# One more head of lag between the transposed shares and their product with the tokens

## The chip, the cores and the metric

The kernel runs on one core of a Trainium2 chip. Its engines are TensorE (PE in the profile, its weight loads PEld), VectorE (DVE), ScalarE (ACT), GpSimd (POOL) and SyncE (SP), which here only issues transfers. The metric is the device time of one execution in microseconds, as the median of several.

## The reference, cut to what matters

A small language model over 4 sequences of 512 tokens, 128 features wide, in float32:

```python
h = embed(x)                                    # tokens, times, pitches, velocities, durations
h = h + causal_attention(layernorm(h))          # layer 0: 8 heads of 128
x = layernorm(h)                                # feed-forward with weights mixed per sequence b:
h = h + gain * layernorm(x + W2 relu(W1 x)) + offset   # W = W_0 + sum_e g[b, e] * TV_W[e], 8 experts,
                                                # g = mean over tokens of a small gate network
h = h + attention(layernorm(h))                 # layer 1: 8 heads of 64, no mask
h = h + moe(layernorm(h))                       # 64 experts 128 -> 256 -> 128, gelu, best 42 of 64 per token
# one head of attention, with x the normed tokens of a sequence:
#   P = softmax(x M_h x^T);  y += (P x) N_h     with M_h = Wq Wk^T, N_h = Wv Wu
```

In the kernel each head uses the products M_h and N_h of its matrices.

## The kernel before, in words

Everything lies transposed: 128 features on the partitions, 2048 tokens along the row. Products that need float32's precision are made of three matmuls on rounded halves: with a = a_hi + a_lo, `three` (lines 173 to 177) issues hi*hi, hi*lo and lo*hi. ScalarE writes a high half by copying a bank to `float32r`, VectorE writes the low half as the difference.

There are 64 heads in a row (`NH`): 8 for each of 4 sequences in layer 0 (n = 0 to 31), then the same in layer 1. Every engine has its own program, which calls `step(n)` for each n; inside a step it works on head n (scores and exponentials) and on earlier heads. Order on an engine is the order written; between engines there are counting semaphores. For head n:

- `query(n)` (TensorE, bank 0; halves QHI on ScalarE, line 604, and QLO on VectorE, line 1004);
- `scores(n, k)` for four blocks of 128 queries (lines 1354 to 1361; banks 1 and 2 in turn; in layer 0 a block sees only 512, 384, 256 or 128 tokens, with a mask added by line 1356). `scores(n, k)` waits for exponential k-2, as it uses its bank;
- `top(k)` (VectorE, line 1014): the negative maximum; `exps(k)` (ScalarE, line 614): the exponential with its sum; `over` (VectorE, line 1027): the reciprocals of the sums, for blocks 0 and 1 together, then 2, then 3;
- `shares_of(n)` (GpSimd, line 395) multiplies exponentials by reciprocals, four times;
- `turn(m, k)` (TensorE, line 1374) transposes shares into banks 3 and 4 in turn. In layer 1 it waits for all four of GpSimd's operations;
- `part(k)`: high halves PTHI on ScalarE (line 623), low halves PTLO on VectorE (line 1021), in two buffers each, by k % 2;
- `mix(m, k)` (TensorE, through `three`): the transposed shares times the sequence's tokens, summed over k in bank 6; it waits for the low half of k;
- bank 6 is copied into halves OHI (ScalarE, line 647) and OLO (VectorE, line 1031), and `project(p)` adds the head's part of the result in bank 7. After a sequence's eighth head VectorE adds bank 7 to the residual (line 1047, `y_add`).

In step n before the change, TensorE works on the scores of head n, transposes and products of head n-1, and the projection of head n-2.

Each step has three places, "a", "b" and "c", at which `beside(n, at)` puts side work: for each sequence the feed-forward, which starts one sequence behind (`start_of(b) = H * (b + 1)`, its parts by the offsets in `FFN`): mean, variance and `spread` of the norms (the inverse root is found by GpSimd in twelve small operations, `root`), the gate, eight `modulate` operations on VectorE (line 875, in offsets 6a to 8a, three in each of two heads and two in the third) that mix the 1029 columns of weights, `up` and `down`; in layer 1 the router of the experts (`ROUTER`: logits, softmaxes, `drop`, `share`, then `turned` and `first`). `tokens(bb)` transposes the next sequence's tokens, `heads(p)` makes the matrices of two heads of layer 1. Side work shares bank 5 in the order of `PLACES`: who writes it waits until the last reader (`side_read`) is done.

After the last head come the last sequence's router and the loop over 64 experts (`rise`, `fall`, `weigh`), to the end of the kernel. All arrays lie at fixed offsets in two arenas, `FA` (float32) and `RA` (float32r).

Of the kernel before, what the change touches and what calls it, by code (L numbers as in the profile page):

```python
# [6 lines left out]
F32 = mybir.dt.float32  # L7
# [10 lines left out]
H = 8  # L18
# [23 lines left out]
def vocabulary_tower(nc, tok, consts, rows, cols, emb, vel_w2t, a0, gfc1t, gfc2t, gfc2b, ffn, a1, rw, rb, ew, eb2,  # L42
                     comb_dram, out):
    ctx = ExitStack()
    with ctx:
# [15 lines left out]
        FA = sb("arena_f32", [128, 21064], F32)  # L61
        RA = sb("arena_f32r", [128, 18688], F32R)
# [14 lines left out]
        RW_ = fa(20032, R_ALL)  # L77
        V2T = FA[0:64, 20032 + R_ALL:20032 + R_ALL + 128]
# [3 lines left out]
        TAB = fa(17965, 768)  # L82
        PH = fa(18733, 384)
        KQ = fa(19117, 384)
        VE = fa(19501, 128)
        VH = fa(19629, 40)
        VSQ = fa(19669, 128)
# [4 lines left out]
        WL = fa(4608, 4096).rearrange("p (w c) -> p w c", w=4)  # L92
# [5 lines left out]
        PTHI = [ra(13312 + 1024 * i, 512) for i in range(2)]  # L98
        PTLO = [ra(13824 + 1024 * i, 512) for i in range(2)]
# [6 lines left out]
        TV = fa(8704, 9 * P0).rearrange("p (e c) -> p e c", e=9)  # L106
        WM = fa(20032, P0)
        H1F = [fa(at, 512) for at in (17965, 18477)]
        GF1 = fa(18989, 128)
        GF2 = fa(19117, 8)  # L110
        GF2B = fa(19125, 8)
        GMB = fa(19133, 128)
# [11 lines left out]
        CB = [fa(8704 + 2048 * i, 2048) for i in range(2)]  # L124
        CT = FA[0:E, 12800:12800 + T]
        LG = fa(14848, 1024).rearrange("p (c e) -> p c e", c=16)
        PR = fa(15872, 1024).rearrange("p (c e) -> p c e", c=16)
        CW = fa(16896, 1024).rearrange("p (c e) -> p c e", c=16)
        LW = fa(18944, 16 * (E + PADS)).rearrange("p (c e) -> p c e", c=16)
        RWT = fa(7684, E)  # L130
        RBT = fa(7748, E)
        EB2 = FA[0:E, 7812:7812 + 128]
# [37 lines left out]
        cbd = [sem(f"ld_comb{i}") for i in range(2)]  # L170
        block = ctx.enter_context(nc.Block())
# [79 lines left out]
        def _(sp):  # L251
# [6 lines left out]
            sp.dma_start(WL, a0).then_inc(ld["a0"], 16)  # L258
# [21 lines left out]
            for e in range(NW):  # L280
                weights(e, e)
# [151 lines left out]
        def _(act):  # L433
# [125 lines left out]
            def beside(n, at):  # L559
                for bb in range(1, 2 * B):  # L560
                    if (n, at) == (H * bb - 1, "a"):
                        tokens(bb)
# [1014 lines left out]
```

## Time and profile before

| | before |
|---|---|
| median of three runs | 1456.8 us (1454.31 to 1457.86) |
| profiled execution | 1457.37 us |
| its span | 1455.6 us |
| TensorE busy | 1368.6 us, 94% of the span |
| VectorE | 1201.5 us, 83% |
| ScalarE | 1002.6 us, 69% |
| GpSimd | 670.8 us, 46% |
| mean granted clock of TensorE | 0.977 of 2.4 GHz |

The span is the time from the first to the last instruction in the profile; the profiled execution's time is measured around it. Busy is the time in which an engine has an instruction in work; matmuls overlap, and their ends are modelled, so the spacing of their starts says more than their length. By time the kernel falls into the start (to about 46 us), layer 0's heads (to about 380), layer 1's (to about 706), the last router (to about 740) and the experts.

### The profile page before, as it was taken

Reading aid. Unit: us, or ns where it says so; the run is one execution under the profiler, and the core shown is the slowest. Engines: PE = TensorE matmul, PEld = TensorE weight load, DVE = VectorE, ACT = ScalarE, POOL = GpSimd, SP = SyncE. Lnnn points to the kernel's source line nnn. Section 1 sums busy time; section 2 is a strip of 40 time slices with the busy share of each in tenths; the row PEclk is TensorE's granted clock in tenths of the full one; section 3 lists DMA queues with packets and bytes.
Section 4 is the critical chain, followed back from the end, with each engine's and each line's share of the span. In section 5 each row is a group of like instructions: output and inputs, shape, how many; then the busy total and the mean of one; then the engine's idle time right before and its main releaser. Section 6 shows DMA issues by size and latency. Waiting matters only on the chain.

```text
span 1455.6 us, 20129 instructions
## 1 busy us (share of the span) xinstructions
PE 1368.6 (94%) x6566; PEld 1086.2 (75%) x6566; DVE 1201.5 (83%) x1752; ACT 1002.6 (69%) x1603; POOL 670.8 (46%) x748
## 2 busy tenths in 40 slices
PE   5899889898989999899699999999999999999998
PEld 4688677776767777677468888888888888888886
DVE  5577858778687777877479999999999999999998
ACT  5566556655656666666457777777777777777776
POOL 0334345545555545343424554455455545545550
PEclk9899999999999999999789999999999999999999
DMA  6100000000000000000023322332332233223331
GB/s 242 29 1 1 1 0 1 2 1 1 20 14 0 1 1 1 1 1 1 1 79 131 122 109 109 139 113 108 114 138 108 108 125 128 108 108 133 120 137 58
DMA packets 21706, 95.15 MB, mean 65 GB/s; under 512 B 2960, under 2 KB 3472, under 8 KB 13200
## 3 DMA queue, kind: packets, MB, share of 16 engines
q1 hardware_dynamic: 21648, 94.42, 17.6%
q8 instruction: 32, 0.52, 0.1%
q14 instruction: 26, 0.21, 0.0%
HBM read 92.83 MB, written 1.57 MB: 65 GB/s over the span
## 4 chain that ended last, share of the span: by engine, by line
PE 76%; DVE 13%; ACT 6%; issue 2%; POOL 2%; DMA 0%; DVEq 0%; ACTq 0%
PE banks L175 21%; PE banks L177 20%; PE banks L176 20%; PE banks L1374 3%; DVE arena_f32r L1021 3%; DVE arena_f L875 3%; DVE small L1014 2%; PE banks L1358 2%; PE banks L1361 2%; PE banks L1354 2%; ACT arena_f32r L623 1%; DVE arena_f32r L1031 1%; ACT arena_f L614 1%; PE banks L1204 1%; ACT arena_f32r L647 1%
## 5 line engine op out<-in xcount | busy, mean ns | idle before, releaser
L1089 DVE TENSOR_TENSOR arena_f<-arena_f 128x1024 f32<-128x1024 f32 x256 | 351.6, 1374 | 28.9 <-DMA arena_f<-comb 13.0
L175 PE MATMUL banks<-arena_f32r 128*128 128x512 f32 (+3 forms) x848 | 342.6, 404 | 34.5 <-DVE arena_f32r L1021 31.0
L395 POOL TENSOR_TENSOR arena_f<-arena_f,small 128x512 f32<-128x512 f32 (+3 forms) x256 | 227.0, 905 | 314.0 <-DVE small L1027 314.0
L1085 DVE TENSOR_TENSOR arena_f32r<-arena_f,arena_f32r 128x1024 fp32r<-128x1024 f32 x256 | 346.4, 1353 | 15.2 <-ACT arena_f32r L664 14.4
L688 ACT ACTIVATE arena_f<-banks,arena_f 128x1024 f32<-128x1024 f32 x252 | 282.4, 1121 | 82.0 <-PE banks L177 82.0
L177 PE MATMUL banks<-arena_f32r 128*128 128x512 f32 (+3 forms) x848 | 327.0, 386 | 0.0
L176 PE MATMUL banks<-arena_f32r 128*128 128x512 f32 (+3 forms) x848 | 326.6, 385 | 0.0
L409 POOL TENSOR_TENSOR arena_f32r<-arena_f,constants 128x256 fp32r<-128x256 f32 x128 | 168.6, 1317 | 342.0 <-DMA arena_f<-in_ew 312.3
L664 ACT ACTIVATE arena_f32r<-arena_f 128x1024 fp32r<-128x1024 f32 x256 | 272.9, 1066 | 77.0 <-PE banks L177 75.3
L175 PE MATMUL banks<-normed_hi,arena_f32r 128*128 128x512 f32 x596 | 241.0, 404 | 5.7 <-ACT arena_f L669 5.7
L177 PE MATMUL banks<-normed_hi,arena_f32r 128*128 128x512 f32 x596 | 238.0, 399 | 0.0
L176 PE MATMUL banks<-normed_lo,arena_f32r 128*128 128x512 f32 x596 | 237.8, 399 | 0.0
L175 PEld LDWEIGHTS banks<-arena_f32r 128*128 128x128 f32 x848 | 160.9, 190 | 95.4 <-DVE arena_f32r L1021 42.5
L614 ACT ACTIVATE arena_f<-banks,small 128x512 f32<-128x512 f32 (+3 forms) x256 | 155.2, 609 | 81.7 <-DVE small L1014 81.7
L412 POOL TENSOR_TENSOR arena_f32r<-arena_f,arena_f32r 128x256 fp32r<-128x256 f32 x128 | 191.5, 1496 | 10.0
L1021 DVE TENSOR_TENSOR arena_f32r<-banks,arena_f32r 128x512 fp32r<-128x512 f32 (+3 forms) x256 | 146.7, 584 | 52.6 <-ACT arena_f32r L623 51.6
L623 ACT ACTIVATE arena_f32r<-banks 128x512 fp32r<-128x512 f32 (+3 forms) x256 | 126.9, 517 | 84.3 <-PE banks L1374 83.9
L177 PEld LDWEIGHTS banks<-arena_f32r 128*128 128x128 f32 x848 | 160.5, 189 | 31.8
L176 PEld LDWEIGHTS banks<-arena_f32r 128*128 128x128 f32 x848 | 161.2, 190 | 29.1 <-issue 1.0
L1014 DVE TENSOR_REDUCE small<-banks 128x1 f32<-128x512 f32 (+3 forms) x256 | 146.6, 583 | 35.9 <-PE banks L1361 35.4
L175 PEld LDWEIGHTS banks<-normed_hi,arena_f32r 128*128 128x128 f32 x596 | 113.5, 190 | 31.3 <-ACT arena_f L669 6.5
L177 PEld LDWEIGHTS banks<-normed_hi,arena_f32r 128*128 128x128 f32 x596 | 113.1, 190 | 27.6
(180 smaller groups left out, 1638.6 us busy)
## 6 DMA issues: line engine op xcount, KB each, us to landing
arena_f<-comb SPq DMA_DIRECT2D x63, 1024.0 KB, 4.7
arena_f<-in_ew SPq DMA_DIRECT2D x64, 257.0 KB, 2.7
arena_f<-in_ffn SPq DMA_DIRECT2D x1, 4630.5 KB, 21.2
arena_f<-in_a SPq DMA_DIRECT2D x1, 2048.0 KB, 10.3
arena_f<-in_tok SPq DMA_DIRECT2D x1, 1024.0 KB, 4.9
arena_f<-in_a SPq DMA_DIRECT2D x1, 1024.0 KB, 8.1
out<-residual SPq DMA_DIRECT2D x2, 512.0 KB, 2.6
comb<-arena_f SPq DMA_DIRECT2D x1, 512.0 KB, 4.2
```

The lines of the kernel that those rows point to most:

```text
L175: pe.matmul(o, w_hi, x_hi, start=start, stop=False, **kw)
L176: pe.matmul(o, w_hi, x_lo, start=False, stop=False, **kw)
L177: return pe.matmul(o, w_lo, x_hi, start=False, stop=stop, **kw)
L395: P.tensor_tensor(PB[i][:, k, 0:w], PB[i][:, k, 0:w], RDEN[:, 4 * i + k:4 * i + k + 1].to_broadcast([128, w]), ALU.mult)\
L412: P.tensor_tensor(WLO[i][:, c], WRAW[i][:, c], WHI[i][:, c].bitcast(F32), ALU.subtract)\
L614: A(PB[i][:, k, 0:w], bank(SBANK[k])[:, 0:w], ACT.Exp, bias=NMAX[:, 4 * i + k:4 * i + k + 1], accum_out=DEN[:, 4 * i + k:4 * i + k + 1]).t ...
L664: A(HHI[k % 2], HG[k % 4], ACT.Copy).then_inc(s["hh"], 1)
L688: g = A(HG[k % 4], bank(4 + 2 * (k % 2), 2), ACT.Gelu, bias=WRAW[i][:, 512 + k // 2:513 + k // 2])
L1014: V.tensor_reduce(NMAX[:, 4 * i + k:4 * i + k + 1], bank(SBANK[k])[:, 0:w], AX.X, ALU.max, negate=True).then_inc(s["nmax"], 1)
L1021: V.tensor_tensor(PTLO[k % 2][:, lo:512], bank(3 + k % 2)[:, lo:512], PTHI[k % 2][:, lo:512].bitcast(F32), ALU.subtract).then_inc(s["pt_lo ...
L1085: V.tensor_tensor(HLO[k % 2], HG[k % 4], HHI[k % 2].bitcast(F32), ALU.subtract).then_inc(s["hl"], 1)
L1089: V.tensor_tensor(HG[k % 4], HG[k % 4], CB[i][:, 1024 * (k % 2):1024 * (k % 2) + 1024], ALU.mult)\
```

## The change

TensorE's products with the tokens move one head back. In step n it now works on the scores of head n, the transposes of head n-1, the products of head n-2 and the projection of head n-3, and the order inside the step is another on TensorE, ScalarE and VectorE. PTHI and PTLO have four buffers, one per k. `step` runs to one or two n more at the end. With that:

- side work starts two heads later (`start_of`), `tokens(bb)` two heads earlier, the four `heads(p)` at other places;
- ScalarE copies the product (OHI) ahead of the last exponential; VectorE takes `over(0, 2)` ahead of `part(1)`, `over(3, 4)` ahead of place c, and the query ahead of place a;
- the float32 arena shrinks by 1792 columns and the float32r arena grows by 2048, so that nearly all offsets shift; layer 1's matrices come in pairs of heads into two small buffers (`WP`), four transfers instead of one; the feed-forward's weights are loaded after the head matrices are made, and the first experts' weights after `heads(3)`.

```diff
-        WL = fa(4608, 4096).rearrange("p (w c) -> p w c", w=4)
+        WL = fa(6656, 4096).rearrange("p (w c) -> p w c", w=4)
+        WP = [FA[0:DH1, 4608 + 1024 * i:5632 + 1024 * i].rearrange("p (w c) -> p w c", w=4) for i in range(2)]
-        PTHI = [ra(13312 + 1024 * i, 512) for i in range(2)]
-        PTLO = [ra(13824 + 1024 * i, 512) for i in range(2)]
+        PTHI = [ra(at, 512) for at in (13312, 14336, 18688, 19712)]
+        PTLO = [ra(at, 512) for at in (13824, 14848, 19200, 20224)]
-        CB = [fa(8704 + 2048 * i, 2048) for i in range(2)]
+        CB = [fa(6668 + 2048 * i, 2048) for i in range(2)]
...
-        HEADS = {0: (28, "b"), 1: (30, "b"), 2: (32, "a"), 3: (36, "b")}
+        HEADS = {0: (30, "b"), 1: (32, "b"), 2: (33, "a"), 3: (34, "c")}
-            return H * (b + 1)
+            return H * (b + 1) + 2
-        PLACES = [((H * bb - 1, "a"), ("tokens", bb)) for bb in range(2 * B)]
+        PLACES = [((H * bb - 3, "a"), ("tokens", bb)) for bb in range(2 * B)]
...
 # ScalarE, step(n)
-                    if 4 * m + k >= 2:
-                        act.wait_ge(s["av"], 4 * m + k - 1)
-                    A(PTHI[k % 2][:, lo:512], bank(3 + k % 2)[:, lo:512], ACT.Copy).then_inc(s["pt_hi"], 1)
+                    if m:
+                        act.wait_ge(s["av"], 4 * m + k - 3)
+                    A(PTHI[k][:, lo:512], bank(3 + k % 2)[:, lo:512], ACT.Copy).then_inc(s["pt_hi"], 1)
```

The order of a step after the change, in the code's names (m is the head):

```text
TensorE: scores(n,0) scores(n,1) mix(n-2,0) turn(n-1,0) mix(n-2,1) turn(n-1,1) query(n+1) scores(n,2) [a]
         mix(n-2,2) turn(n-1,2) scores(n,3) [b] mix(n-2,3) turn(n-1,3) project(n-3) [c]
ScalarE: exps(0) part(0) exps(1) part(1) query(n+1) [a] part(2) exps(2) [b] OHI(n-2) exps(3) part(3) [c]
VectorE: top(0) part(n-2,3) y_add top(1) part(n-1,0) over(0,2) part(n-1,1) query(n+1) [a]
         top(2) part(n-1,2) over(2,3) [b] top(3) OLO(n-2) over(3,4) [c]
```

and before it, in layer 1:

```text
TensorE: scores(n,0) scores(n,1) turn(n-1,0) turn(n-1,1) project(n-2) [a] scores(n,2) mix(n-1,0) turn(n-1,2)
         mix(n-1,1) [b] turn(n-1,3) scores(n,3) query(n+1) [c] mix(n-1,2) mix(n-1,3)
ScalarE: exps(0) part(0) part(1) exps(1) [a] part(2) exps(2) [b] part(3) query(n+1) exps(3) OHI(n-1) [c]
VectorE: OLO(n-2) top(0) top(1) part(0) part(1) y_add [a] top(2) over(0,2) part(2) [b]
         over(2,3) top(3) part(3) query(n+1) [c] over(3,4)
```

## Rows read from the trace of the kernel before

**Rows 1.** Stretches: length, busy us of each engine (instructions), TensorE's granted clock, DMA share, GB/s

```profile
384.00:700.00 316.00, 293.25 (x1508) 226.95 (x1508) 239.58 (x558) 197.73 (x467) 148.84 (x210) 0.99 0.01 5
740.00:1455.00 715.00, 710.11 (x3049) 573.12 (x3048) 671.82 (x511) 553.19 (x506) 347.17 (x240) 1.00 0.31 115
```

**Rows 2.** TensorE's waits, 60 to 700 us: total us, times, longest

```profile
PE banks L175 <- DVE arena_f32r L1021: 30.2, 38, 2.3
PE banks L1374 <- POOL arena_f L395: 6.4, 8, 1.7
PE banks L1219 <- POOL small L332: 5.6, 4, 2.4
```

**Rows 3.** Instructions by time, a head of layer 0: start, length, [idle before]

```profile
91.50 0.60 ACT L604 ACTIVATE arena_f32r<-banks 128x512 fp32r<-128x512 f32 x1 [0.40 <-PE banks L177]
...
98.53 0.60 ACT L604 ACTIVATE arena_f32r<-banks 128x512 fp32r<-128x512 f32 x1 [0.39 <-PE banks L177]
```

**Rows 4.** Instructions by time, heads of layer 1

```profile
564.92 0.47 PE L175 MATMUL banks<-arena_f32r 128*128 128x512 f32 x1 [0.34 <-DVE arena_f32r L1021]
...
565.23 0.40 PE L176 MATMUL banks<-arena_f32r 128*128 128x512 f32 x1
...
565.46 0.39 PE L177 MATMUL banks<-arena_f32r 128*128 128x512 f32 x1
...
569.31 0.60 ACT L604 ACTIVATE arena_f32r<-banks 128x512 fp32r<-128x512 f32 x1 [0.81 <-PE banks L177]
...
578.99 0.60 ACT L604 ACTIVATE arena_f32r<-banks 128x512 fp32r<-128x512 f32 x1 [0.78 <-PE banks L177]
```

**Rows 5.** Instructions by time, layer 1: two in a row, and an exponential

```profile
555.60 2.04 POOL L395 TENSOR_TENSOR arena_f<-arena_f,small 128x512 f32<-128x512 f32 x2 [4.36 <-DVE small L1027]
...
562.07 1.28 DVE L1014 TENSOR_REDUCE small<-banks 128x1 f32<-128x512 f32 x2
...
579.48 0.68 ACT L614 ACTIVATE arena_f<-banks,small 128x512 f32<-128x512 f32 x1
580.05 0.20 ACT L614 ACTIVATION_READ_ACCUMULATOR arena_f<-banks,small 128x1 f32 x1
```

**Rows 6.** Mixing heads by time; the L875 row is minimum/median/maximum ns

```profile
154.39 0.68 DVE L1014 TENSOR_REDUCE small<-banks 128x1 f32<-128x512 f32 x1
...
157.82 3.38 POOL L395 TENSOR_TENSOR arena_f<-arena_f,small 128x512 f32<-128x512 f32 x3 [4.43 <-DVE small L1027]
...
166.44 0.69 DVE L818 TENSOR_TENSOR arena_f32r<-banks,arena_f32r 128x512 fp32r<-128x512 f32 x1 [0.90 <-ACT arena_f32r L493]
...
175.04 0.69 DVE L1014 TENSOR_REDUCE small<-banks 128x1 f32<-128x512 f32 x1 [0.18 <-PE banks L1361]
...
417.49 0.59 ACT L604 ACTIVATE arena_f32r<-banks 128x512 fp32r<-128x512 f32 x1
...
457.23 0.60 ACT L604 ACTIVATE arena_f32r<-banks 128x512 fp32r<-128x512 f32 x1 [0.81 <-PE banks L177]
...
L875 DVE SCALAR_TENSOR_TENSOR arena_f<-arena_f,small x32: 1276/1284/2109, 156.0 to 441.1; 128x1029 f32<-128x1029 f32 x32
```

**Rows 7.** The first heads: a matmul by time, and a stretch

```profile
49.71 0.58 PE L1354 MATMUL banks<-normed_hi,arena_f32r 128*128 128x256 f32 x1 [1.32 <-ACT arena_f L614]
...
50.00:55.00 5.00, 4.31 (x15) 3.00 (x15) 1.61 (x6) 1.74 (x7) 2.80 (x4) 0.50 0.00 0
```

**Rows 8.** The last heads, instructions by time

```profile
679.76 0.61 DVE L926 MAX8 small<-arena_f 128x8 f32<-128x66 f32 x4
...
693.69 0.39 PE L1361 MATMUL banks<-normed_hi,arena_f32r 128*128 128x512 f32 x1
...
706.50 0.69 DVE L1047 TENSOR_TENSOR residual<-banks,residual 128x512 f32<-128x512 f32 x1 [1.05 <-PE banks L177]
```

**Rows 9.** The page's costliest group: count, busy us, mean ns, idle before

```profile
L1089 DVE TENSOR_TENSOR arena_f<-arena_f 128x1024 f32<-128x1024 f32 x256 | 351.6, 1374 | 28.9 <-DMA arena_f<-comb 13.0
```

More of the change, by code:

```diff
@@ L606, in step @@
             def step(n):
-                first, second = n < NH, 1 <= n <= NH
+                first, second, third = n < NH, 1 <= n <= NH, 2 <= n <= NH + 1
                 m = n - 1
@@ L627, in step @@
                     part(0)
-                    part(1)
-                if first and layer(n) == 0:
-                    exps(0)
                 if first:
                     exps(1)
+                if second:
+                    part(1)
+                if n + 1 < NH:
+                    query(n + 1)
                 beside(n, "a")
@@ L638, in step @@
                 beside(n, "b")
-                if second:
-                    part(3)
-                if n + 1 < NH:
-                    query(n + 1)
+                if third:
+                    p = n - 2
+                    act.wait_ge(s["av"], 4 * p + 4)
+                    A(OHI[p % 2], bank(6), ACT.Copy).then_inc(s["o_hi"], 1)
                 if first:
@@ L653, in _ @@
             query(0)
-            for n in range(NH + 1):
+            for n in range(NH + 2):
                 step(n)
@@ L1006, in step @@
             def step(n):
[L1007 to L1008 removed]
+                first, second, third = n < NH, 1 <= n <= NH, 2 <= n <= NH + 1
+                i = n % 2
                 def top(k):
@@ L1027, in over @@
                     V.reciprocal(RDEN[:, 4 * i + lo:4 * i + hi], DEN[:, 4 * i + lo:4 * i + hi]).then_inc(s["rden"], 1)
+                if first:
+                    top(0)
+                if third:
+                    part(n - 2, 3)
+                if n % H == 3 and n > H:
+                    b = batch(n) - 1
+                    dve.wait_ge(s["y_mm"], b + 1)
+                    if b >= B:
+                        dve.wait_ge(s["off_out"], b - B + 1)
+                    V.tensor_tensor(bchunk(HT, b % B), bank(7), bchunk(HT, b % B), ALU.add).then_inc(s["y_add"], 1)
+                if first:
+                    top(1)
+                if second:
+                    part(n - 1, 0)
+                if first:
+                    over(0, 2)
+                if second:
+                    part(n - 1, 1)
+                if n + 1 < NH:
+                    query(n + 1)
+                beside(n, "a")
+                if first:
+                    top(2)
+                if second:
+                    part(n - 1, 2)
+                if first:
+                    over(2, 3)
+                beside(n, "b")
+                if first:
+                    top(3)
                 if third:
@@ L1069, in _ @@
             gains()
-            for n in range(NH + 2):
+            for n in range(NH + 4):
                 step(n)
@@ L1406, in step @@
             def step(n):
-                first, second, third = n < NH, 1 <= n <= NH, n >= 2
-                m = n - 1
-                late = first and layer(n) == 0
+                first, second, third, fourth = n < NH, 1 <= n <= NH, 2 <= n <= NH + 1, n >= 3
                 if first:
@@ L1445, in _ @@
             query(0)
-            for n in range(NH + 2):
+            for n in range(NH + 3):
                 step(n)
```

177 lines of the change are left out of this document (76 added, 101 removed).

## The prediction

> **What bounds the kernel now.** I read the stretches first [rows 1]: from 740 us on TensorE is busy 710.1 of 715 us. That is the 64 experts, which the change leaves as they are. What can be won lies in the two attentions (60 to 700 us); in the stretch of layer 1, TensorE is busy 293.3 of 316 us. TensorE's table of waits over 60 to 700 [rows 2] says for what it waits: 30.2 us in 38 waits for VectorE's low half of transposed shares (line 1021), which `mix` multiplies; 6.4 us in 8 for GpSimd's normalised shares, which `turn` transposes; 5.6 us in 4 for GpSimd's Newton root, which `spread` transposes. Some 42 us are on the table, not more. Then the time of one head, from `query` to `query` on ScalarE: 7.03 us in layer 0 without side work [rows 3], 9.68 in layer 1 [rows 4], where a 0.34 us wait of line 175 on line 1021 stands in nearly every head. The long waits lie where VectorE mixes the feed-forward's weights (line 875: three times in each of two heads, twice in a third) [rows 6].
>
> **Unit times**, as spacing from start to start, which is what a queue pays. A 512-column matmul 0.23, so a block of three 0.70: S (a block of scores), M (a product of `mix`), Q (query), P (projection). T, four transposes, 0.35, and 0.1 more for the first matmul behind it (0.31 to the second, not 0.23) [rows 4]. A 128x512 operation: VectorE 0.6, GpSimd 1.0 [rows 5], ScalarE 0.5 (578.99 to 579.48) [rows 4, 5]; an exponential 0.57 to the read of its sum and 0.20 for that, 0.77 together [rows 5]. Numbers below without a row are sums of these.
>
> **The change, part by part.** The base is the profiled execution: span 1455.6, 1457.37 with what lies around it.
>
> (a) *Heads of layer 1 without much side work.* 4 S, 4 M, Q and P make 7.0, 4 T 1.8, small restarts the rest of 9.2, which is 9.68 less the wait and the restart behind it. Does the new order keep 9.2? From the end of M(n-2,3): ScalarE copies the product (0.2 + 0.6), takes exp(3) (0.77), VectorE inverts (0.2), GpSimd multiplies (1.1), so T(n,0) can start 2.9 us on. TensorE has T, P, S, S, M before it, 3.3 us. S(n+1,1) needs exp(3) out of its bank 1.6 us on and comes at 1.9. VectorE's own ring (ten operations at 0.6, three reciprocals, and the waits for exponentials behind `top`) comes to 7.7. Nothing new ends last, with 0.3 us of room. Some 15 heads save 0.35 to 0.48 each: -5.5. Ends: 0, if the room is not there, and -7.
>
> (b) *T waiting for GpSimd*, 6.4 us in 8 [rows 2]. `over(3, 4)` stood behind place c on VectorE, so a mixing in c held up the last share; now it stands ahead of c. -2.5; ends 0 and -6.4.
>
> (c) *`spread` waiting for the root*, 5.6 us in 4, longest 2.4 [rows 2]. Place b now lies behind S(n,3), in layer 0 some 4.9 us into a head where it was 4.0, and GpSimd's root is no later. Two long waits lose 1.1 each: -2.3; ends 0 and -5.6.
>
> (d) *Heads with mixing.* VectorE sets their length. From top(0) of head 15 to that of head 17 is 20.65 us, 10.3 a head [rows 6], against 7.03 of TensorE. My walk of the new order in layer 0: `top`, low half, `top` to 1.7; then `over(0, 2)` stands directly behind a quarter-wide low half, and VectorE idles 0.6 for exp(1); 0.1 for ScalarE's part(1), 0.25 for the query, 0.3 for exp(2). Without mixing 6.3, with three at 1.2 to 1.8 it is 10.7: +0.4 a head, three heads, two batches: +2.4. What speaks the other way is in the 10.3: the next batch's tokens (0.9 idle and 0.7 work at 166.44 [rows 6]) leave these heads. In layer 1 the same walk gives 12.5 a head; the rows have 39.7 for three, 13.2 [rows 6]: -2.1 for the last batch, and 0 for the third, which moves from layer 0 to layer 1. Sum about 0. Ends: -12, if the waits were latency and the longer lag hides them, and +12 (12 heads with 1 us more idle).
>
> Mixing takes 1.28 us in the median and up to 2.11; GpSimd's three multiplications beside it take 3.38 [rows 6]. The Trainium skill (SBUF — State Buffer, section "SBUF: two separate sides") states that a VectorE operation with two inputs in SBUF and a GpSimd operation that reads SBUF lock each other out for a whole instruction. The trace agrees: 2.11 is 0.83 over the median. By that rule, as GpSimd's first multiplications now start ahead of the mixing in place a, one mixing more per head would be held up by 0.83, some 8 times, +6.6, inside the upper end.
>
> (e) *Heads in which the router drops experts.* `drop` runs in all three places, 1.3 us each (MAX8 x4 is 0.61 of it [rows 8]). VectorE's ring is 7.7 + 3.9 = 11.6 against 9.2 of TensorE, 2.4 over; before it was about 1.8 over. Two heads (the third is in g): +1; ends -2 and +3.
>
> (f) *Fill.* Head 1's query now fills the gap ahead of S(0,2), but M begins a step later. Before, TensorE was granted 0.50 here, the level of 1.2 GHz, after it had stood 1.3 us [rows 7]. For S(3,0) I get 64 us at the full level and 69 with as much time at the lower one; the old order less the 2.8 us of work now postponed has 68.8. -1.5; ends -4.5 and +2.
>
> (g) *Drain.* From the start of S(63,3)'s last matmul to the addition of the last projection (line 1047) it was 12.8 us [rows 8]. Now: T(63,0) 3.9 in, behind GpSimd; low halves 0 and 1 to 6.9; on VectorE three drops (3.9), low half 2 and the head's product to 12.1; low half 3; `share` 1.5; then `turned`, M(63,3), P(62), two copies, P(63): 18.0. Of the 5.2 more, 4.4 is TensorE work (3 M, T, 2 P, `turned`) that no longer lies ahead of S(63,3): +0.8; ends -1 and +4.
>
> (h) *Memory and transfers.* Everything in the first arena shifts, and the share buffers start at float 6668. The mixing reads rows of 1029 floats, so at odd starts, and takes 1.25 ns an element in the median [rows 6]; the experts' scaling reads the share buffers at even starts and takes 1.34 in the mean [rows 9]. So the shift costs 0; ends 0 and +5, if the experts' VectorE (28.9 us of idle ahead of that line [rows 9]) were slowed. The moved loads (pairs of heads, weights of experts 0 to 3, the feed-forward's) are due tens of us ahead of their use, and SP has nothing behind them that is needed sooner: 0.
>
> Sum: -5.5 - 2.5 - 2.3 + 0 + 1 - 1.5 + 0.8 + 0 = -10.0, and 1457.4 - 10.0 = 1447.4. The median of the three runs lies 0.6 below the profiled run: 1446.8, so **1447 us**.
>
> **Rivals.**
> *R1, the long waits are latency.* If the waits in heads with mixing go too (-12 in d), the sum is -22: 1435. For it: line 175 waiting on line 1021 is what the table names, and exactly that gets a head more. Against: `top` gets none, and the scores of the next heads need it.
> *R2, nothing moves.* T and S follow GpSimd and exp(3) by 0.3 us only; if (a) and (b) give nothing the sum is -2.0: 1455. For it: the low half of the last quarter is made in the same step in which mix(n-2,3) wants it, so that quarter has no whole head of lag.
> *R3, slower.* ScalarE's copy of the head's product now stands ahead of exp(3) and waits for M(n-2,3). Once that chain (2.9) is longer than TensorE's 3.3, T(n,0) is late in each of layer 1's 32 heads. Two hops of 0.2 more than I take do it. At 0.4 a head in place of (a) and (b) the sum is -2.0 + 12.8: 1468. For it: ScalarE's side work in place b comes ahead of the copy. Against: the hops in the rows are short.
>
> **Chances.** Forecast (1438 to 1452) 0.50; R1 (below 1438) 0.13; R2 (1452.4 to 1461.2) 0.20; R3 0.17. 0.3%, 4.4 us, is about what a measurement of this kernel can tell from no change: faster 0.63, within 0.20, slower 0.17. The range takes in most of R1 and the better part of R3: 1431 to 1464.
>
> **What would show it.** (a): no wait on low halves between 528 and 670 us, and 9.2 from query to query. (b): waits for line 395 down to 4 us. (c): the longest wait for the root near 1.3. (d): top(0) 10.7 apart in layer 0, and idle time ahead of the reciprocals of `over(0, 2)`. (g): 18 us from the last scores to the addition. The prediction is wrong if layer 1's heads stay at 9.6 or more, if scores there wait for exponentials, or if heads with mixing fall below 9 us.

## The result, and the profile after

The changed kernel takes 1454.3 us (median of 20 runs), the one before 1456.2 (20 runs): a ratio of 0.9981, 95% interval 0.9973 to 0.9989. That is 1.9 us less where the prediction had 10. One of the 20 executions of the changed kernel took 1903.6 us, at a mean granted clock of 0.653 against 0.971 to 0.980 in the others; it is of a slower state and not in the ratio. The profiled execution took 1454.5 us with a span of 1452.7, against 1457.37 and 1455.6.

In the changed kernel the lines are numbered anew: the maxima are line 1022, exponentials 622, reciprocals 1035, GpSimd's shares 403, `turn` 1385, high and low halves of shares 631 and 1029, the halves of a head's product 651 and 1069, the query copy 612, the query's low half 1012, `modulate` 883, `three` 177 to 179, scores 1365 to 1372.

TensorE's table of waits of the changed kernel, 60 to 704 us (total, times, longest):

```profile
PE banks L1365 <- ACT arena_f L622: 24.7, 22, 2.8
PE banks L1385 <- DVE arena_f32r L1029: 8.0, 7, 1.6
PE banks L177 <- DVE arena_f32r L1069: 3.9, 2, 2.1
PE banks L1279 <- DVE normed L861: 3.0, 1, 3.0
PE banks L1222 <- ACT arena_f L513: 2.9, 5, 0.8
...
PE banks L1230 <- POOL small L340: 1.0, 2, 0.5
PE banks L1385 <- POOL arena_f L403: 0.3, 1, 0.3
```

Compare it with [rows 2]. The 30.2 us of `mix` waiting for low halves are gone, so are GpSimd's 6.4 (0.3 left) and most of the root's 5.6 (1.0 left). In their place TensorE stands 24.7 us ahead of the scores for exponentials, which the table before does not have at all, and 8.0 us ahead of `turn` for low halves.

Heads without much side work, by the query copies on ScalarE: one of layer 0, then one of layer 1.

```profile
98.10 0.60 ACT L612 ACTIVATE arena_f32r<-banks 128x512 fp32r<-128x512 f32 x1
105.09 0.60 ACT L612 ACTIVATE arena_f32r<-banks 128x512 fp32r<-128x512 f32 x1
...
554.85 0.60 ACT L612 ACTIVATE arena_f32r<-banks 128x512 fp32r<-128x512 f32 x1
563.84 0.60 ACT L612 ACTIVATE arena_f32r<-banks 128x512 fp32r<-128x512 f32 x1
```

6.99 in layer 0 against 7.03 [rows 3], and 8.99 in layer 1 where [rows 4] had 9.68; heads 51 to 53 together take 28.4 us in place of 30.4. So in such heads of layer 1 the lag does what it should, and a little more.

The heads in which VectorE mixes weights tell the other half. From the copy of the query of each sequence's first head with mixing, over five heads (14 to 18, 22 to 26, 30 to 34, 38 to 42 before; two later after, as the change postpones the feed-forward by two steps): length, busy us of TensorE, weight loads, VectorE, ScalarE and GpSimd (instructions), granted clock, DMA share, GB/s. Before:

```profile
151.44:201.05 49.61, 42.16 (x246) 33.15 (x247) 40.14 (x82) 29.47 (x79) 21.04 (x26) 0.97 0.00 1
233.88:283.93 50.05, 44.35 (x259) 35.05 (x259) 41.08 (x86) 30.70 (x81) 25.27 (x40) 0.97 0.00 1
315.05:371.78 56.73, 50.69 (x275) 39.91 (x275) 45.68 (x90) 34.80 (x85) 27.49 (x40) 0.97 0.00 1
407.18:468.49 61.31, 53.99 (x269) 41.81 (x269) 50.38 (x86) 37.35 (x82) 30.34 (x39) 0.97 0.00 1
```

After:

```profile
157.02:207.49 50.47, 43.66 (x236) 34.23 (x234) 39.25 (x79) 28.37 (x78) 22.45 (x23) 0.90 0.00 1
237.71:289.27 51.56, 44.41 (x254) 35.06 (x252) 41.74 (x85) 29.39 (x80) 27.49 (x38) 0.93 0.00 1
320.69:384.18 63.49, 56.35 (x281) 44.13 (x280) 51.58 (x92) 36.49 (x87) 30.12 (x39) 0.92 0.06 19
418.38:480.70 62.32, 56.19 (x262) 43.13 (x261) 51.68 (x85) 36.27 (x80) 32.93 (x38) 0.92 0.02 5
```

These groups of 20 heads grew from 217.7 to 227.8 us. VectorE is busy in 184.3 of the 227.8 and idle in 43.6; TensorE is busy in 200.6, so the busy shares do not say which of them sets the length. The chain of work that ended last says more: 2.8% of the whole span, some 41 us, is mixing on VectorE, of the 47 us that it takes in all (2.7% in the kernel before). The third group grew most (6.8): it used to lie partly in layer 0, where blocks are narrower, and lies wholly in layer 1 now, and it holds three `heads(p)` steps in place of two. So part of its growth is other work and no loss, as experiment 1 shows. Look also at the clock column: 0.97 fell to 0.90 to 0.93, where the heads between the groups have 1.00 (207.49 to 237.71 us, 289.27 to 320.69 and 384.18 to 418.38).

By stretches the 2.9 us between the two spans are, with query copies and first instructions as marks: to query 3, -6.6 (2.8 of it is work that now comes later); from query 3 to query 63, 613.3 to 610.2, -3.1; from query 63 to the last addition, 23.2 to 31.8, +8.7; the last router -1.9; the experts +0.1.

### The profile page after: what moved, and what is told of

The parts are those of the page before. It is cut to its first block, busy times and chain, and to the rows that moved or that the text cites. A ratio compares the mean times of both kernels' runs of the same rounds, so it can differ in the third digit from the quotient of the medians.

```text
span 1452.7 us, 20133 instructions
## 1 busy us (share of the span) xinstructions
PE 1370.0 (94%) x6566; PEld 1094.5 (75%) x6566; DVE 1220.0 (84%) x1752; ACT 1005.4 (69%) x1603; POOL 677.6 (47%) x748
## 4 chain that ended last, share of the span: by engine, by line
PE 81%; DVE 10%; ACT 5%; issue 2%; POOL 1%; DMA 1%; SPq 0%; DVEq 0%; ACTq 0%; POOLq 0%
PE banks L177 21%; PE banks L178 21%; PE banks L179 21%; PE banks L1385 5%; DVE arena_f L883 3%; PE banks L1369 3%; PE banks L1365 3%; PE banks L1372 2%; DVE small L1022 2%; ACT arena_f L622 2%; DVE arena_f32r L1029 1%; PE banks L1215 1%; DMA arena_f<-in_a 1%; PE banks L1222 1%; ACT arena_f32r L631 1%
## 5 line engine op out<-in xcount | busy, mean ns | idle before, releaser
L403 POOL TENSOR_TENSOR arena_f<-arena_f,small 128x512 f32<-128x512 f32 (+3 forms) x256 | 236.1, 933 | 305.1 <-DVE small L1035 304.8
L1029 DVE TENSOR_TENSOR arena_f32r<-banks,arena_f32r 128x512 fp32r<-128x512 f32 (+3 forms) x256 | 150.4, 587 | 56.7 <-ACT arena_f32r L631 52.6
L177 PEld LDWEIGHTS banks<-arena_f32r 128*128 128x128 f32 x848 | 163.4, 193 | 41.2 <-DVE arena_f32r L1069 5.3
L178 PEld LDWEIGHTS banks<-arena_f32r 128*128 128x128 f32 x848 | 162.9, 192 | 31.9 <-issue 3.6
L179 PEld LDWEIGHTS banks<-arena_f32r 128*128 128x128 f32 x848 | 161.8, 191 | 32.0
L631 ACT ACTIVATE arena_f32r<-banks 128x512 fp32r<-128x512 f32 (+3 forms) x256 | 131.5, 514 | 63.7 <-PE banks L1385 63.4
L1385 PE MATMUL banks<-constants,arena_f 128*128 128x128 f32 x832 | 140.0, 283 | 9.6 <-DVE arena_f32r L1029 8.0
L1385 PEld LDWEIGHTS banks<-constants,arena_f 128*128 128x128 f32 x832 | 106.3, 145 | 41.0 <-issue 12.9
```

The source lines that it names most:

```text
L177: pe.matmul(o, w_hi, x_hi, start=start, stop=False, **kw)
L178: pe.matmul(o, w_hi, x_lo, start=False, stop=False, **kw)
L179: return pe.matmul(o, w_lo, x_hi, start=False, stop=stop, **kw)
L403: P.tensor_tensor(PB[i][:, k, 0:w], PB[i][:, k, 0:w], RDEN[:, 4 * i + k:4 * i + k + 1].to_broadcast([128, w]), ALU.mult)\
L1385: ins = pe.transpose(bank(3 + k % 2)[:, 128 * c:128 * (c + 1)], PB[m % 2][:, ORDER[l].index(c), 128 * j:128 * (j + 1)], ident)
```

## The experiments

Two theories at the start. **A**: the lag gains what it should, and VectorE gives it back in the heads where it has its own work to do, because the new order of its program has waits for ScalarE with that work behind them rather than beside them. **B**: there is nothing to give back, since TensorE's waits only changed their name in every head. Others (C to L) stand with their runs. Where a run's ratio is given, it is to the kernel before, run on the same chip; an interval is 95%.

**1. The lag with and without mixing.** Seven of each sequence's eight mixing operations work on 8 of their 1029 columns, in both kernels. The computation leaves most of the mixing out:

```
-  V.scalar_tensor_tensor(WM, TV[:, 1 + e, :], G[:, b, e:e + 1], ...)
+  w = P0 if e == 0 else 8
+  V.scalar_tensor_tensor(WM[:, 0:w], TV[:, 1 + e, 0:w], G[:, b, e:e + 1], ...)
```

> The kernel before, with seven of the eight weight-mixing operations of each sequence working on 8 of their 1029 columns: most of the mixing is left out of the computation, nothing else. In the heads with mixing TensorE stood 43.8 us beyond its nominal spacing in the kernel before and 56.4 us in the changed one. Theory A (what the lag gains on low halves is given back in the heads with mixing, because VectorE's own work there, 1.4 us a mixing operation, fills the head): without that work most of the 43.8 us goes, 1456 - 36 = about 1420 us. Theory B (the gain of the lag was never there: TensorE merely waits for exponentials in place of low halves, in every head): the same time here, so this run alone does not tell them apart; its partner does.

> The changed kernel with the same work left out (seven of eight mixing operations of each sequence on 8 of 1029 columns). Theory A: the heads with mixing become clean heads, where the lag gains 0.6 to 0.95 us a head in layer 1, so the lag is worth 12 to 16 us against its partner without mixing: about 1405 us. Theory B: the lag is worth what it is worth in the whole kernel, 2 us: about 1418 us. If the two kernels without mixing lie within 3 us of one another, A falls.

Measured: 1434.25 us (ratio 0.9848, 0.9834 to 0.9862) without the lag, 1418.87 (0.9751, 0.9729 to 0.9772) with it. Without mixing the lag is worth 15.4 us, with it 1.9. From query 3 to query 63 it is 590.0 against 574.9, so 15.1 us; the whole kernels have 613.3 and 610.2. Mixing therefore costs 23.4 us in this stretch before the change and 35.3 after. B falls. Both kernels came out 14 us slower than A had them: I had taken most of the stall in these heads for mixing, and it is little more than half.

The same pair prices the five-head groups. Without mixing they take 42.8, 44.1, 51.4 and 54.5 us before the change and 41.9, 43.7, 54.6 and 53.8 after. So mixing costs 24.9 us in the four before and 33.7 after, and of the third group's 6.8 us more, 3.2 are there without mixing too. That group in the two thinned kernels:

```profile
304.22:355.61 51.39, 48.46 (x275) 38.95 (x275) 38.42 (x90) 34.70 (x85) 26.48 (x40) 1.00 0.00 1
303.56:358.18 54.62, 51.62 (x281) 40.98 (x280) 44.35 (x92) 36.31 (x86) 28.22 (x39) 1.00 0.07 22
```

**2. The first reciprocal where it was.**

```
-  if first: over(0, 2)          # ahead of part(n - 1, 1)
...
   top(2)
+  over(0, 2)
```

> The changed kernel with one thing undone: the first reciprocal of a head goes back behind the third maximum (as before), so that GpSimd starts its multiplications later. In the changed kernel VectorE stands 16.2 us ahead of this reciprocal for the exponentials. Theory A (VectorE's order of waits): the next instruction, the low half of share 1, needs a ScalarE copy that is issued behind the same exponentials, so the wait only changes its name: 1453 to 1457 us, no change against 1454.3. Theory C (GpSimd, started earlier, now multiplies while VectorE mixes and the two slow each other: one mixing operation takes 1468 ns in the changed kernel, 1396 in the one before): mixing falls back to about 1400 ns and the 12.6 us lost in the heads with mixing come back in part, 1448 us. Theory D (the early reciprocal is what lets the shares come in time): slower, 1460 us.

Measured: 1454.54 us (0.9987, 0.9973 to 1.0001): no change, as A had it. The groups of the low half and of `modulate` on VectorE, 60 to 690 us (count, busy us, mean ns, idle before), in this kernel:

```profile
L1029 DVE TENSOR_TENSOR arena_f32r<-banks,arena_f32r 128x384 fp32r<-128x384 f32 (+1 forms) x250 | 146.6, 586 | 77.4 <-ACT arena_f32r L631 75.8
...
L883 DVE SCALAR_TENSOR_TENSOR arena_f<-arena_f,small 128x1029 f32<-128x1029 f32 x32 | 46.6, 1455 | 0.1
...
L1035 DVE RECIPROCAL small<-small 128x2 f32<-128x2 f32 x189 | 30.0, 159 | 9.6 <-ACT arena_f L622 7.5
```

and in the changed kernel:

```profile
L1029 DVE TENSOR_TENSOR arena_f32r<-banks,arena_f32r 128x512 fp32r<-128x512 f32 x249 | 146.4, 588 | 53.4 <-ACT arena_f32r L631 49.4
...
L883 DVE SCALAR_TENSOR_TENSOR arena_f<-arena_f,small 128x1029 f32<-128x1029 f32 x32 | 47.0, 1468 | 0.1
...
L1035 DVE RECIPROCAL small<-small 128x1 f32<-128x1 f32 x187 | 30.4, 162 | 27.7 <-ACT arena_f L622 27.0
```

The kernel before the change has

```profile
L875 DVE SCALAR_TENSOR_TENSOR arena_f<-arena_f,small 128x1029 f32<-128x1029 f32 x32 | 44.7, 1396 | 0.1
...
L1027 DVE RECIPROCAL small<-small 128x2 f32<-128x2 f32 x186 | 29.0, 156 | 2.2 <-ACT arena_f L614 1.1
```

Undoing the early reciprocal moves the idle time from the reciprocal (27.7 to 9.6) to the low half (53.4 to 77.4), for ScalarE makes that half's partner behind the same exponentials. So the early reciprocal is not by itself what costs the time. Of the other changes in order only that of ScalarE's copy is undone alone (experiment 7); the early query on VectorE was not tried. The mixing hardly gets shorter (1468 to 1455 ns), and all that it grew by the change is 32 times 72 ns, 2.3 us, so C, the collision with GpSimd, can explain 2.3 us and not the loss.

**3. Mixing into the waits.** In the changed kernel VectorE's mixing of place "a" goes ahead of the reciprocal that waits; then that of "b" too. As a control, "a" goes between low halves 0 and 1 in the kernel before as well, whose first reciprocal stands behind `top(2)`. The edit in the changed kernel:

```
   part(n - 1, 0)
+  mixing("a")                   # what stood in beside(n, "a")
   over(0, 2)
   part(n - 1, 1)
   query(n + 1)
   beside(n, "a")
   top(2)
   part(n - 1, 2)
+  mixing("b")                   # e3_mix_ab alone
   over(2, 3)
```

> The changed kernel with VectorE's mixing operation of place a moved ahead, from behind the queries to right behind the low half of share 0, so that VectorE mixes while ScalarE takes the exponentials of scores 1. Theory A: VectorE's waits for ScalarE in the heads with mixing (about 1.1 us a head ahead of the first reciprocal and low half 1) are covered by work it has to do anyway. 12 of the 16 heads whose places are 'a' gain 0.5 to 1 us: 1454.3 - 8 = about 1446 us. Theory C (VectorE and GpSimd slow each other): this mixing now lies beside GpSimd's idle time, so a mixing operation gets shorter too, and the same side. Theory E (TensorE's wait for the exponentials is set by ScalarE's own load and not by VectorE): no change, 1454; if mixing ahead of the reciprocal makes the shares late, 1460.

> The kernel before (no extra lag) with the same edit as in e2_mix_a: VectorE's mixing operations of place a go from behind the low halves of shares 0 and 1 to between the two. Theory A (the extra lag is what makes VectorE's order in a head with mixing matter; with it a head's low halves are no longer on TensorE's path, so the mixing can cover waits for ScalarE, without it the low halves are urgent and mixing ahead of one makes TensorE wait): 1455.5 + 0 to + 10 us, say 1460, so the lag is worth some 20 us once VectorE's order fits it. Rival F (the early mixing would have helped either way, the lag has no part in it): about 1440 us, as much gain as the 19 us that it gave in the changed kernel.

> e2_mix_a (1435.2 us) with VectorE's mixing of place b also moved, to ahead of the second reciprocal (which waits for the exponentials of scores 2). Theory A: the 27.7 us of idle time ahead of the reciprocals in the changed kernel are left at 23.7 in e2_mix_a, some 1 us in a head; mixing covers it in the 8 heads with a place b: 1435.2 - 4 = 1431 us. Theory G (the reciprocal releases GpSimd's multiplication of share 1 and 2, and with it the transposes of the next head): the mixing of 1.4 us makes them late: 1440 us.

Measured: e2_mix_a 1435.19 us (0.9858, 0.9844 to 0.9873); b_mix_a 1453.36 (0.9973, 0.9956 to 0.9990); e3_mix_ab 1431.92 (0.9824, 0.9794 to 0.9854). One reordering on VectorE is worth 19 us with the lag and 2.6 without it: with it, the change (the lag with its new orders) is worth 18 us in place of 1.9. A had less than half of the size of e2_mix_a (8) and was close on e3_mix_ab (4, measured 3.3). For b_mix_a it expected a loss of up to 10 and there was a small gain, so its reason, that low halves are urgent without the lag, is not shown; what stands is that without the lag this edit wins little. What it looks like, VectorE by time around the query copy of head 34, changed kernel:

```profile
344.22 0.69 DVE L1029 TENSOR_TENSOR arena_f32r<-banks,arena_f32r 128x512 fp32r<-128x512 f32 x1 [0.32 <-ACT arena_f32r L631]
345.41 0.69 DVE L1012 TENSOR_TENSOR arena_f32r<-banks,arena_f32r 128x512 fp32r<-128x512 f32 x1 [0.50 <-ACT arena_f32r L612]
347.42 0.42 DVE L834 SCALAR_TENSOR_TENSOR arena_f32r<-banks,arena_f32r 128x256 fp32r<-128x256 f32 x1 [1.32 <-ACT arena_f32r L508]
347.76 0.41 DVE L836 TENSOR_TENSOR arena_f32r<-banks,arena_f32r 128x256 fp32r<-128x256 f32 x1
348.10 1.28 DVE L883 SCALAR_TENSOR_TENSOR arena_f<-arena_f,small 128x1029 f32<-128x1029 f32 x1
349.29 0.69 DVE L1022 TENSOR_REDUCE small<-banks 128x1 f32<-128x512 f32 x1
```

and the same place in e3_mix_ab, where the lines are 1031 (low half), 1043 (reciprocal), 1014 (query) and 1024 (maximum):

```profile
331.92 0.69 DVE L1031 TENSOR_TENSOR arena_f32r<-banks,arena_f32r 128x512 fp32r<-128x512 f32 x1
332.52 1.28 DVE L883 SCALAR_TENSOR_TENSOR arena_f<-arena_f,small 128x1029 f32<-128x1029 f32 x1
333.72 0.16 DVE L1043 RECIPROCAL small<-small 128x2 f32<-128x2 f32 x1
333.80 0.67 DVE L1031 TENSOR_TENSOR arena_f32r<-banks,arena_f32r 128x512 fp32r<-128x512 f32 x1
334.39 0.68 DVE L1014 TENSOR_TENSOR arena_f32r<-banks,arena_f32r 128x512 fp32r<-128x512 f32 x1
335.10 0.42 DVE L834 SCALAR_TENSOR_TENSOR arena_f32r<-banks,arena_f32r 128x256 fp32r<-128x256 f32 x1
335.44 0.42 DVE L836 TENSOR_TENSOR arena_f32r<-banks,arena_f32r 128x256 fp32r<-128x256 f32 x1
335.77 0.68 DVE L1024 TENSOR_REDUCE small<-banks 128x1 f32<-128x512 f32 x1
```

In the changed kernel there are three idle times of 0.32, 0.50 and 1.32 us (the last for a copy of layer 1's head matrices, which only a few heads have), and then the 1.28 us of mixing ahead of `top(2)`, which the exponentials and the next scores wait for. In e3_mix_ab the mixing runs while ScalarE works, none of the three is left, and the maximum follows at once. The five-head groups of e2_mix_a:

```profile
157.09:201.77 44.68, 39.28 (x236) 30.71 (x234) 37.39 (x79) 28.16 (x79) 22.46 (x23) 1.00 0.00 1
...
310.53:369.05 58.52, 51.77 (x281) 40.85 (x280) 50.10 (x92) 36.54 (x87) 31.16 (x39) 1.00 0.07 20
...
sum 208.69, PE 185.88 PEld 144.85 DVE 177.94 ACT 130.15 POOL 114.90; mean PE 46.47 PEld 36.21 DVE 44.48 ACT 32.54 POOL 28.72
```

227.8 fell to 208.7: 12.8 us less of VectorE's idle time (43.6 to 30.8) and 6.3 less of its busy time. Part of the latter is the mixing itself:

```profile
L883 DVE SCALAR_TENSOR_TENSOR arena_f<-arena_f,small 128x1029 f32<-128x1029 f32 x32 | 44.1, 1379 | 0.1
```

1379 ns in place of 1468, 32 times: 2.8 us. So most of the 19 us is time in which VectorE had stood: the cause that A names, shown by moving one operation.

**4. Is it TensorE's clock?** In the changed kernel's groups the granted clock is 0.90 to 0.93 and in e2_mix_a's 1.00. TensorE's lost work is at most the length times what is missing to 1: 5.0 + 3.6 + 5.1 + 5.0 = 18.7 us, against 6.5 before the change and 1.8 in e2_mix_a (its last group has 0.97). That is nearly as much as the whole difference, so it had to be tried: discarded products (fillers) where TensorE stood. Besides the two places shown, `fill(n, 2)` stands ahead of `turn(n - 1, 1)`.

```
+  def fill(n, at):
+      for _ in range(FILL[at].get(n, 0)):
+          pe.matmul(bank(0), QHI[n % 2][:, 0:128], XHI[:, c:c + 512], start=True, stop=True)
   fill(n, 0); scores(n, 0); fill(n, 1); scores(n, 1)
```

> The changed kernel, where TensorE fills its longest waits in twelve heads (17 to 19, 25 to 27, 33 to 35, 42, 43, 56, 57) with products whose result is thrown away: 3 to 11 of them (0.23 us each) ahead of the instruction that waited 0.9 to 2.8 us in the trace, 102 in all, 23 us in place of as much idle time. Nothing of the computation is left out and no wait is taken away. Theory K (the clock): in the changed kernel TensorE's granted clock is under full in heads 17 to 57 for a loss of up to 22 us of work (before 10, in e2_mix_a 5), each time behind one of these waits; if it is the idle time that lets the clock fall, the filled kernel keeps it and the time falls by 10 to 15 us: about 1442 us. Theory L (the clock has nothing to do with it, the waits alone count): TensorE starts no useful instruction earlier, and those fillers that are too many cost some: 1454 to 1460 us.

Measured: 1451.09 us (0.9956, 0.9942 to 0.9971), 3.2 us less than the changed kernel, not 10 to 15. There are 96 fillers, some 22 us, where the expectation counts 102. Its groups:

```profile
156.56:207.80 51.24, 46.75 (x256) 36.74 (x254) 39.23 (x79) 28.48 (x78) 22.46 (x23) 0.93 0.00 1
238.04:289.72 51.68, 47.61 (x273) 37.45 (x271) 41.75 (x85) 29.41 (x80) 27.49 (x38) 0.97 0.00 1
321.17:383.01 61.84, 58.41 (x307) 45.59 (x306) 51.78 (x92) 36.26 (x86) 30.14 (x39) 1.00 0.06 19
417.24:478.13 60.89, 56.95 (x282) 43.12 (x281) 51.49 (x85) 36.12 (x80) 32.95 (x38) 1.00 0.02 5
```

The clock stays up (0.93, 0.97, 1.00, 1.00; the loss falls from 18.7 to 5.1 us) and VectorE's busy time is the same 184.3, and so, within 2.2 us, is the length. K's first half is shown: with work in the waits the clock stays up, so here it was the idle time that let it fall. Its second half fell: the higher clock brought little. TensorE's waits for exponentials ahead of the scores went from 24.7 us to 7.9, still in 20 places, so there the exponentials mostly still came after the fillers. The 22 us of fillers replaced 16.8 us of these waits; the 5 us beyond them may have cost time. So the clock is worth 3 us of the 19, and at most some 8.

**5. The drop and the router.** The drop of places "a" and "b" moved into the same two waits on top of e3_mix_ab; the router one head earlier, in the changed kernel alone and on top:

```
-  "logits": (5, "a"), "turned": (7, "b"), "first": (7, "c")
+  "logits": (4, "b"), "turned": (6, "b"), "first": (7, "a")
-  if f == 6: drop(b)
+  if f == 5: drop(b)            # and its fellows one head earlier
```

> The changed kernel with the router's steps from the logits on one head earlier (drop of the largest in head 5 of each round in place of 6, shares in 6 in place of 7). In the changed kernel the stall in the heads with the drop and the shares is 18.9 us against 11.7 before, and the drain from the last query to the last addition 31.8 against 23.2. If the drain is long because the last of these steps stand in it: the drain falls by 3 to 5 us and the time to about 1450 us. If the drain is long because one more head's mixes and projection stand in it (20.8 us from the last scores to the addition): no change, 1454 us. For the drop heads alone both theories expect nothing: the same work stands at the same place of a head, one head earlier.

> e3_mix_ab (1431.9 us) with the drop of the largest router values (places a and b of its head) also moved ahead of the reciprocals, as the mixing was. In e2_mix_a the heads 48 to 50 and 56 to 58 still lose 12.2 + 4.6 + 7.4 us or so beyond nominal spacing as in the changed kernel. Theory A: the drop, 8 operations of 0.2 us with loads between them, some 2.5 us a place, covers waits of about 1 us each: 2 to 4 us less, 1429 us. Rival: 2.5 us is more than the wait that it fills, so shares come late and the head grows: 1435 us.

> g2_drop with the router's steps one head earlier as in e5_router. There heads 47 to 50 took 47.6 us in place of 50.4 and heads 55 to 58 42.0 in place of 42.8, but from the last query to the last addition 34.2 us in place of 31.8, since the last drop then lies beside the last head's own shares. Both should hold here too: 1 us under g2_drop, about 1428 us. If the early drop has already covered the waits, the two gains are one and the same and the drain's loss is left: 1431 us.

> e3_mix_ab (1431.9 us) with the router's drop of places a and b moved ahead of the reciprocals, and the whole drop of the last sequence in its place (g2_drop, 1428.8 us, left out two of its three rounds, 8 of 12 pairs of operations, in the stretch behind the last head). Question: is the loss in the heads with the drop of the same kind as in those with mixing (work of VectorE behind its waits, which work moved into the waits takes back)? In g2_drop the head pairs 49 and 57 took 12.4 and 10.6 us against 13.3 and 12.7. If so, in the whole kernel: 1431.9 - 2.4 = 1429.5 us, up to 2 us more if the rounds left out lay on the path: 1429 to 1431. If g2_drop's gain was only the work left out: 1432 us.

> g3_drop with the router's steps one head earlier, the whole drop of the last sequence in its place (g1_best, 1428.5 us, left out all three rounds of it). If the earlier router helps as in e5_router (1.2 us): 1429 us. If its loss in the drain cancels its gain once the drop covers waits: the time of g3_drop plus 0 to 1 us, 1431 us.

Measured: e5_router 1453.09 us (0.9975, 0.9959 to 0.9992), 1.2 less than the changed kernel, in the noise; the second theory has the time, but not where it goes: eight heads (47 to 50, 55 to 58) fell from 93.2 to 89.6 us, but from query 63 to the last addition it took 34.2 in place of 31.8. g2_drop 1428.84 and g1_best 1428.51 (they leave out 2 and 3 of the 3 rounds of the last sequence's drop, behind the last head); with the whole drop g3_drop 1431.49 (0.9826, 0.9810 to 0.9843) and **g4_drop_router 1427.71 us (0.9801, 0.9786 to 0.9815)**. The eight heads take 93.2 us in e3_mix_ab, 90.8 in g3_drop, 88.4 in g4_drop_router. So by the lengths of these heads moving the drop wins 2.4 us, as theory A has it, and the earlier router adds 2.4; the total of g3_drop (1431.5, against 1431.9) does not show its 2.4 us, so that the drop heads have the cause of those with mixing is likely and not shown. g4_drop_router is 2% below the kernel before and 1.8% below the changed one.

**6. Where the steps of the head matrices stand,** on top of e2_mix_a:

```
-  HEADS = {0: (30, "b"), 1: (32, "b"), 2: (33, "a"), 3: (34, "c")}
+  HEADS = {0: (30, "b"), 1: (31, "b"), 2: (34, "b"), 3: (36, "b")}
```

> e2_mix_a (1435.2 us) with the four steps of the second layer's head matrices out of most of the mixing heads of the third sequence (steps 30, 31, 34, 36 in place of 30, 32, 33, 34). Theory H (these moved steps are part of what the change lost: heads 33 to 35 take 13.8, 13.0 and 13.3 us in e2_mix_a against 12.3, 13.3 and 11.1 in heads 41 to 43, which have the same work without them): 1435.2 - 3 = 1432 us. Rival: these heads are long for another reason, and the steps only move the stall: 1435.

Measured: 1440.57 us (0.9884, 0.9855 to 0.9912), 5.4 slower than e2_mix_a, and 7.1 in the traces from query 3 to query 63. Heads 33 and 35 fell (13.8 to 11.8, 13.3 to 11.9), but 32 rose (8.4 to 11.2) and 37 (11.4 to 17.1). Two instructions of TensorE by time, and head 37 as a stretch:

```profile
316.86 0.65 PE L1240 MATMUL banks<-constants,small 128*128 128x128 f32 x4 [1.54 <-DVE arena_f32r L836]
...
376.60 1.36 PE L1232 MATMUL banks<-constants,arena_f 128*128 128x1 f32 x8 [1.54 <-DVE arena_f32r L836]
...
370.79:387.85 17.06, 15.52 (x69) 12.60 (x68) 8.02 (x18) 9.72 (x21) 7.98 (x15) 0.80 0.15 46
```

In place "b" of steps 31 and 36, which lie within the lengths of heads 32 and 37, a norm's step now follows directly in the shared bank 5, and TensorE stands until VectorE has read the head matrices out; in head 37 the clock is 0.80 as well. H expected 3 us less: it was right on two of the heads that it looked at and missed their neighbours.

**7. ScalarE's copy behind the exponentials.**

```
-  A(OHI[p % 2], bank(6), ACT.Copy)
   exps(3)
+  A(OHI[p % 2], bank(6), ACT.Copy)
```

> The changed kernel, ScalarE taking the exponentials of scores 3 ahead of its copy of the finished product (OHI) and no longer behind it. The third rival of the prediction held that this copy, which waits for TensorE's last mix, makes the exponentials and all behind them late. In the changed kernel TensorE waits 24.7 us for exponentials. If the copy is what makes them late: 5 to 15 us less, about 1445 us. If the exponentials are late because VectorE's maximum is (theory A): no change, or VectorE's low half of the product, which waits for the copy, comes later and its idle time of 16.3 us grows: 1454 to 1460 us.

Measured: 1487.43 us (1.0198, 1.0181 to 1.0214), 33 slower. On VectorE, 60 to 690 us:

```profile
L1069 DVE TENSOR_TENSOR arena_f32r<-banks,arena_f32r 128x512 fp32r<-128x512 f32 x58 | 40.1, 692 | 69.2 <-ACT arena_f32r L653 69.2
```

Its idle time ahead of the product's low half is 69.2 us where the changed kernel has 16.3, and the last reciprocal stands behind it, so GpSimd's last share comes late: `turn` waits 8.2 us for GpSimd, 22 times, in place of 0.3, and 15.0 us for low halves in place of 8.0. The changed kernel's order is the better one, and the prediction's third rival had the sign of this copy wrong. A had the direction and not the size (1454 to 1460). The run shows the mechanism that A rests on, in heads without mixing too: one wait on an in-order VectorE, moved by one exponential (0.77 us), costs 0.6 to 1.1 us in most of layer 1's heads, 23 us of the 33.

## Why the prediction was wrong

*What bounds the kernel* held: the experts took 721.6 and 721.7 us, the gain and the loss lie in the attentions.

*(a) to (c), the heads without mixing.* The mechanism was right and the size too small: -10.3 predicted for the three, -15.1 measured on the thinned pair, drop heads included. A clean head of layer 1 gained 0.69 at 8.99, where the walk stopped at 9.2; GpSimd's waits fell by 6.1 (2.5 said), the root's by 4.6 (2.3 said). The products and transposes of a head come to 8.8 by the prediction's own unit times, so of the 0.4 us of small restarts that it kept in the 9.2 half went too; why was not tried.

*(d), heads with mixing, is the step that failed.* 0 predicted, +11.9 measured (35.3 - 23.4), at the upper end given. The step put the wait on VectorE and the mixing behind it at nothing. The walk saw it: "`over(0, 2)` stands directly behind a quarter-wide low half, and VectorE idles 0.6", and the profile shows 27.0 us ahead of the reciprocals that is put down to exponentials, where the kernel before has 1.1. Two errors made it 0. In layer 1 I subtracted 2.1 us from the last sequence by setting a walk without collisions against a measured 13.2 a head; its five-head group took 1.0 us more than before. And I called the third sequence's move into layer 1 free, when mixing costs 8.9 us in its group (63.49 - 54.62) where it cost 5.3 (56.73 - 51.39). The heads that the step calls 15 and 17 are 14 and 16; its 10.3 us a head stands. The deeper error: I looked for what the new order makes late on TensorE and not for what on VectorE could run while it waits.

*The lock of VectorE and GpSimd.* The rule of the Trainium skill (SBUF — State Buffer, section "SBUF: two separate sides") was given 6.6 us here. Mixing rose from 1396 ns to 1468 in the mean, 32 times, 2.3 us. The trace agrees with the sign and has a third of the size.

*(e), drop heads.* +1 predicted, -2 to +3 as its ends. Heads 48 to 50 and 56 to 58 took 40.0 + 34.0 = 74.0 us where 46 to 48 and 54 to 56 had 67.2: +6.7, beyond the upper end. The cause is probably that of (d): moving the drop ahead of the waits (g3_drop) takes 2.4 of it back in the heads; the earlier router (g4_drop_router) takes another 2.4.

*(f), fill.* -1.5 predicted; the first scores of head 3 start at 65.97 us where they started at 71.58, less 2.8 of postponed work: -2.8, inside its ends. The clock in this stretch is 0.86 where it was 0.50 [rows 7]:

```profile
50.00:55.00 5.00, 3.50 (x19) 2.48 (x18) 2.37 (x8) 2.71 (x9) 2.64 (x4) 0.86 0.00 0
```

*(g), drain.* 18.0 us predicted from the start of the last scores' last matmul to the addition, by time:

```profile
684.58 0.39 PE L1372 MATMUL banks<-normed_hi,arena_f32r 128*128 128x512 f32 x1
...
703.67 0.69 DVE L1069 TENSOR_TENSOR arena_f32r<-banks,arena_f32r 128x512 fp32r<-128x512 f32 x1 [2.11 <-ACT arena_f32r L651]
705.41 0.69 DVE L1045 TENSOR_TENSOR residual<-banks,residual 128x512 f32<-128x512 f32 x1 [1.06 <-PE banks L179]
```

It is 20.8, so +3.6 and not +0.8 on [rows 8]: the steps were in the sum, but the last head's product and its halves come one after the other behind the drop, with idle times of 2.11 and 1.06. Unforeseen, the last router was 1.9 us shorter (clock 0.76 and not 0.68 between 700 and 740 us).

*(h), memory.* 0, and 0 measured: experts as above, mixing at its best 1272 ns against 1276.

The sum: from query 3 to query 63, -9.3 predicted and -3.1 measured; the two ends together -0.7 predicted and, by (f) and (g), +0.8 measured (the stretches above give them +2.1, as their marks lie elsewhere in a step); the last router 0 and -1.9. The prediction says that it is wrong "if scores there wait for exponentials". They do, but in the heads with mixing and the drop; in the clean heads of layer 1, for which I wrote it, hardly.

*The rivals.* R2's time (1455) is the measured one, but its reason was not: it had (a) and (b) give nothing, and they gave the most. R1's -22 us is nearly what e2_mix_a shows (-20 against the kernel before): the waits in mixing heads were in good part latency that could be hidden, but by VectorE's order on top of the lag, not by the lag alone, as R1 had it.

## What to carry to other kernels

Here one more step of lag moved the limit from the engine that waited to the in-order engine that feeds it. After such a change list, for that engine, each wait and the work that could stand ahead of it, and move the work with no partner of its own (here the mixing) there. Do this in the same change: alone the lag was worth 1.9 us and the reordering 2.6, together 21, and with the mixing of "b", the drop and the router moved too, 28. Price a heads' group with side work by its own measured rows, with all of its fellows, not by a walk of the clean head.

## What the runs showed of the hardware

The granted clock of TensorE fell in heads with waits of 0.9 to 2.8 us, from 1.00 in their clean neighbours to 0.90 to 0.93 over five heads, and was 0.93 to 1.00 there when 96 discarded products stood in those waits. The Trainium skill (TensorE: Matmul & The Clock Gate, section "HAM oscillation — how this bites in real kernels") describes waits that let the clock drop and are paid for again and again; the trace agrees on the drop. What such a drop costs is another matter: up to 18.7 us of TensorE's work were lost to it here, and saving 13.6 of them brought 3.2, with 22 us of discarded products added.

The same mixing operation takes from 1272 to 2149 ns. The long ones mostly lie beside work of GpSimd, but not all that do are long: in the kernel before, two that began 0.3 and 0.9 us after the first of GpSimd's multiplications (at 169.11 and 334.60 us) took 1.84 and 1.28 us. Its mean went 1468, 1455, 1379 ns through runs that only moved it or its neighbours. What of the remaining 3.5 us in VectorE's shorter busy time in e2_mix_a belongs to which operation was not separated, nor was it tried why e3_mix_ab to g3_drop shows less in its total than in its heads.
